# Exponentials of an attention over two score tiles at a time, with the score matmuls waiting by pairs

## The chip, the cores and the metric

The kernel runs on one core of a Trainium2 chip, as one launch. The metric is the device time of that launch in microseconds (us). Five engines take part, each with its own queue in program order: TensorE (PE; its weight loads are shown apart as PEld), VectorE (DVE), ScalarE (ACT), GpSimd (POOL) and the queue that issues DMAs (SP). They wait for each other by counters.

## The reference

Four layers run one after another on an image of 4 x 64 x 64 x 128. Only the first has to do with the change: two 3x3 convolutions, a gate, and a causal attention over the 4096 positions of each image with one set of 4-wide queries and keys and 16-wide values.

```
c1 = conv_same(elu(x), W1, b1);  c2 = conv_same(c1, W2, b2)
a, b = split(c2, 2);             c3 = a * sigmoid(b)
q, k, v = f @ Wq + bq, f @ Wk + bk, f @ Wv + bv          # f = c3 as (B, 4096, 128)
dot = (q . k) / scale - (1 - mask) * 1e10                # mask: strictly lower triangle
e = exp(dot - max(dot)) * mask
atten = (e / (sum(e) + 1e-10)) @ v
x = x + c3 + tile(atten, 8) @ W3 + b3
```

Layers 1 and 3 are an attention over positions in a fixed space, layer 2 a gated product with a layer norm. They follow the first layer in each image and are the same before and after.

## The kernel before

All engines loop over the four images (batches). The 4096 positions of an image are cut into 8 chunks of 512. The first layer runs in 11 steps, s = 0 to 10, and a step is a pipeline over chunks: in step s TensorE does the convolution taps of chunk s, the score tiles for the row maxima of chunk s-1, the exponential tiles of chunk c = s-2 and the output of chunk s-3. The order within a step is written out by hand: 27 slots, u = 0 to 26. A slot issues one tap of three matmuls (L298 to L300), then the score tiles that fall into it (L391), then the exponential tiles (L415). In steps 6 and 7 the taps end with slot 17, since no chunk is left for the first convolution, and steps 8 and 9 have no taps at all.

Chunk c has 4(c+1) exponential tiles, j = 0 to 4c+3, spread over slots 3 to 26: tile j holds the scores of 128 keys against the 512 queries of the chunk. TensorE writes it to one of two PSUM banks, bT for even j and bT+1 for odd j (L415, with one more matmul for the mask, L419, in the last four tiles). ScalarE takes the exponential of it into `prob`, eight slots of 128 x 512 (L795). After tile 4g+5 TensorE issues the weighted sums of group g, which are four matmuls over the tiles 4g to 4g+3 (`attend`, L431); the last group follows at the end of the step. From there a short chain goes over ScalarE (L831), VectorE (L1121) and TensorE (L439, L440 and three more) to the output of the chunk. `exp_tile` waits for `exp_done`, which ScalarE raises after each exponential: tile j >= 2 needs the exponential of tile j-2, the last reader of its bank.

Other work that the prediction speaks of: VectorE reduces each score tile to row maxima (L1058), and the two banks of those tiles are freed by it (`s_drained`). In slot 23 TensorE projects chunk s to queries and keys (L298 with c3h), for which ScalarE (L820) and GpSimd (L1316) prepare the operands; ScalarE copies the result (L823, L824). At slot 26 ScalarE copies the first convolution of chunk s+2 (L704), VectorE takes its low part (L915), and the next step begins with a transpose of x (L326) and of the maxima (L305).

Of the kernel before, what the change touches and what calls it, by code (L numbers as in the profile page):

```python
# [15 lines left out]
ACT = mybir.ActivationFunctionType  # L16
# [99 lines left out]
def build_program(nc, x, W1, b1, W2, b2, Wq, bq, Wk, bk, Wv, bv, W3, b3, gamma1,  # L116
                  Wleft, bleft, Wright, bright, Wgate, bgate, Weq, beq, Wout, bout, ln_scale, ln_bias, gamma3, out):
    ctx = ExitStack()
    with ctx:
# [173 lines left out]
        def _(pe):  # L293
# [107 lines left out]
            def exp_tile(c, j):  # L401

                e = exp_base(c) + j
                if j == 0:
                    pe.wait_ge(S["mrow_ready"], c + 1)
                    if c >= 1:
                        pe.wait_ge(S["den_added"], c)
                elif j == 1:
                    if c >= 1:
                        pe.wait_ge(S["z_copied"], c)  # L410
                else:
                    pe.wait_ge(S["exp_done"], e - 1)
                bank = bT + j % 2
                diag = j >= TILES * c
                last = mm(psum[:, bank, :], kop[:, j * P:(j + 1) * P], qop[:, c % 3, :], start=True, stop=not diag)  # L415
                if diag:
                    r = j - TILES * c
                    o = (TILES - 1 - r) * P
                    last = mm(psum[:, bank, :], identb[:], mask_k[:, o:o + CHUNK], start=False, stop=True)  # L419
                last.then_inc(S["t_filled"], 1)  # L420
# [253 lines left out]
        def _(act):  # L674
# [104 lines left out]
            with act.Fori(0, B) as b:  # L779
# [4 lines left out]
                for s in range(CHUNKS + 3):  # L784
                    ce = s - 2
                    for u in range(STEPS):
                        if valid(ce):
                            for j in share(4 * (ce + 1), u, STEPS, 3):
                                e = exp_base(ce) + j
                                if e == 0:  # L790
                                    act.wait_ge(S["out_left"], 1)
                                act.wait_ge(S["t_filled"], e + 1)
                                if e >= 8:
                                    act.wait_ge(S["pv_done"], (e - 8) // 4 + 1)
                                a(prob[:, e % 8], psum[:, bT + j % 2, :], ACT.Exp).then_inc(S["exp_done"], 1)  # L795
                        if u == 1 and valid(s - 3):
                            cy = s - 3
                            act.wait_ge(S["mh_mm"], cy + 1)
                            if cy >= 1:
                                act.wait_ge(S["y_ready"], cy)  # L800
                            a(zbuf[:], psum[:, bT + 1, :], ACT.Copy).then_inc(S["z_copied"], 1)
                        if u == 1 and s + 4 < CHUNKS:
                            elu_exp(s + 4)
                        if u == 0 and valid(ce):
                            act.wait_ge(S["s_filled"], score_base(s) + 1)
                            bank = bS + score_base(s) % 2
                            for g in (0, 2):
                                a(qop[g * G32:g * G32 + 1, ce % 3, :], psum[g * G32:g * G32 + 1, bank, :], ACT.Copy).then_inc(S["mrow_h"], 1)
                        if u == 5 and s + 4 < CHUNKS:
                            elu_high(s + 4)  # L810
                        if s < CHUNKS:
                            if u == 10:
                                act.wait_ge(S["gate_mm"], s + 1)
                                a(th[:], psum[:, bB, :], ACT.Tanh, scale=0.5, bias=bias[:, B2B:B2B + 1]).then_inc(S["th_ready"], 1)
                            if u == 18:
                                act.wait_ge(S["value_mm"], s + 1)
                                a(ah[:], psum[:, bC, :], ACT.Identity, scale=0.5, bias=bias[:, B2A:B2A + 1]).then_inc(S["ah_ready"], 1)
                            if u == 20:
                                act.wait_ge(S["c3_ready"], s + 1)
                                a(c3h[:], c3[:], ACT.Copy).then_inc(S["c3h_ready"], 1)  # L820
                            if u == 24:
                                act.wait_ge(S["qk_mm"], s + 1)
                                a(qop[:, s % 3, :], psum[:, bB, :], ACT.Identity, bias=bias[:, QB:QB + 1]).then_inc(S["qh_ready"], 1)  # L823
                                a(kop[:, s * CHUNK:(s + 1) * CHUNK], psum[:, bC, :], ACT.Identity, bias=bias[:, KB:KB + 1]).then_inc(S["kh_ready"], 1)  # L824
                            if u == 26 and s + 2 < CHUNKS:
                                c1_high(s + 2)
                    if valid(ce):
                        act.wait_ge(S["pv_done"], pv_base(ce + 1))
                        if ce >= 1:
                            act.wait_ge(S["mh_mm"], ce)  # L830
                        a(atth[:], psum[:, bP, :], ACT.Copy).then_inc(S["att_h"], 1)  # L831
# [583 lines left out]
```

## Time and profile before

| | |
|---|---|
| three runs | 3198.56, 3198.82, 3203.97 us |
| median | 3198.82 us |
| span of the profiled execution, first to last instruction | 3197.7 us |
| median less that span (what lies around it) | 1.1 us |
| TensorE busy | 2823.3 us, 88% of the span |
| VectorE, ScalarE, GpSimd busy | 47%, 43%, 18% |
| mean granted TensorE clock | 0.945 of full speed |
| exponentials of the attention (L795) | 576, of 597 ns each |

The profiled execution has no time of its own beside its span; the span lies 1.1 us below the median of the runs. A matmul's end is modelled and matmuls overlap, so that TensorE's busy time is an upper figure; the weight load of a matmul (PEld) is the event that waits when the matmul's operand or bank is not free. In the last batch step 6 runs from 2613.18 to 2649.73 us of the span, step 7 to 2689.73, step 8 to 2729.07 and step 9 to 2760.24.

### The profile page before, as it was taken

Reading aid. Unit: us, or ns where it says so; the run is one execution under the profiler, and the core shown is the slowest. Engines: PE = TensorE matmul, PEld = TensorE weight load, DVE = VectorE, ACT = ScalarE, POOL = GpSimd, SP = SyncE. Lnnn points to the kernel's source line nnn. Section 1 sums busy time; section 2 is a strip of 40 time slices with the busy share of each in tenths; the row PEclk is TensorE's granted clock in tenths of the full one; section 3 lists DMA queues with packets and bytes.
Section 4 is the critical chain, followed back from the end, with each engine's and each line's share of the span. In section 5 each row is a group of like instructions: output and inputs, shape, how many; then the busy total and the mean of one; then the engine's idle time right before and its main releaser. Section 6 shows DMA issues by size and latency. Waiting matters only on the chain.

```text
span 3197.7 us, 34362 instructions
## 1 busy us (share of the span) xinstructions
PE 2823.3 (88%) x12944; PEld 2068.0 (65%) x12984; DVE 1498.5 (47%) x2352; ACT 1372.4 (43%) x2469; POOL 572.7 (18%) x651
## 2 busy tenths in 40 slices
PE   5999789699899979969989997996998999799698
PEld 4765377578676537747767653774876765387577
DVE  2456433733255643373325564347342456424734
ACT  2334544444233454435423345544452334544444
POOL 1100021520111001061011000106111100110611
PEclk8999899899999989979999998997998999899899
DMA  2000000000000000000000000000000000000001
GB/s 58 1 1 1 1 1 1 1 1 27 27 1 1 1 1 1 1 1 1 27 27 1 1 1 1 1 1 1 1 27 28 1 1 1 1 1 1 1 1 40
DMA packets 43473, 22.74 MB, mean 7 GB/s; under 512 B 4768, under 2 KB 43296, under 8 KB 43296
## 3 DMA queue, kind: packets, MB, share of 16 engines
q1 hardware_dynamic: 43296, 20.39, 2.3%
q8 instruction: 110, 1.80, 0.2%
q14 instruction: 67, 0.55, 0.1%
HBM read 11.99 MB, written 8.39 MB: 6 GB/s over the span
## 4 chain that ended last, share of the span: by engine, by line
PE 73%; DVE 14%; ACT 5%; issue 3%; POOL 3%; SPq 1%; another core or an unknown queue 0%; DMA 0%; POOLq 0%; DVEq 0%; ACTq 0%
PE psum L298 19%; PE psum L299 18%; PE psum L300 18%; PE psum L415 5%; PE psum L431 4%; PE psum L391 3%; PE psum L551 2%; DVE mpart L1058 2%; PE psum L305 1%; ACT prob L795 1%; ACT kop L748 1%; DVE kop L1099 1%; DVE kop L991 1%; DVE rden L1069 1%; DVE prob L1174 1%
## 5 line engine op out<-in xcount | busy, mean ns | idle before, releaser
L991 DVE TENSOR_TENSOR kop<-res,kop 128x1024 fp32r<-128x1024 f32 x256 | 313.6, 1225 | 824.9 <-ACT kop L748 824.9
L795 ACT ACTIVATE prob<-psum 128x512 f32<-128x512 f32 x576 | 334.3, 597 | 501.0 <-PE psum L415 339.4
L1058 DVE TENSOR_REDUCE mpart<-psum 128x1 f32<-128x512 f32 (+2 forms) x576 | 359.9, 637 | 360.4 <-PE psum L391 359.0
L748 ACT ACTIVATE kop<-res 128x1024 fp32r<-128x1024 f32 x256 | 271.4, 1060 | 380.5 <-PE psum L300 379.3
L298 PE MATMUL psum<-kop,planes 128*128 128x512 f32 x1024 | 412.9, 403 | 10.4 <-issue 10.4
L300 PE MATMUL psum<-kop,planes 128*128 128x512 f32 x1024 | 406.5, 397 | 0.0
L299 PE MATMUL psum<-kop,planes 128*128 128x512 f32 x1024 | 405.9, 396 | 0.0
L298 PE MATMUL psum<-planes 128*128 128x512 f32 x640 | 266.4, 416 | 59.4 <-POOL planes L1255 30.4
L739 ACT ACTIVATE res<-psum 128x1024 f32<-128x1024 f32 x192 | 196.7, 1024 | 234.3 <-PE psum L300 221.2
L415 PE MATMUL psum<-qop,kop 128*128 128x512 f32 x576 | 252.5, 449 | 16.6 <-ACT prob L795 13.3
L299 PE MATMUL psum<-planes 128*128 128x512 f32 x640 | 257.7, 403 | 0.0
L300 PE MATMUL psum<-planes 128*128 128x512 f32 x640 | 255.7, 399 | 0.0
L391 PE MATMUL psum<-kop,qop 128*128 128x512 f32 (+2 forms) x576 | 239.5, 425 | 14.7 <-DVE mpart L1058 13.6
L298 PE MATMUL psum<-planes,w2h 128*128 128x512 f32 x576 | 237.6, 413 | 4.5 <-DVE planes L915 4.5
L299 PE MATMUL psum<-planes,w2h 128*128 128x512 f32 x576 | 232.9, 404 | 0.0
L300 PE MATMUL psum<-planes,w2l 128*128 128x512 f32 x576 | 232.8, 404 | 0.0
L298 PEld LDWEIGHTS psum<-kop,planes 128*128 128x128 f32 x1024 | 193.4, 189 | 55.2 <-issue 13.4
L300 PEld LDWEIGHTS psum<-kop,planes 128*128 128x128 f32 x1024 | 192.7, 188 | 46.7
L299 PEld LDWEIGHTS psum<-kop,planes 128*128 128x128 f32 x1024 | 192.6, 188 | 41.7
L415 PEld LDWEIGHTS psum<-qop,kop 128*128 128x128 f32 x576 | 110.9, 196 | 155.3 <-ACT prob L795 85.6
L1264 POOL COPY kept_exps<-res 128x512 f32<-128x512 f32 x128 | 82.3, 643 | 656.7 <-ACT res L739 656.7
L298 PEld LDWEIGHTS psum<-planes 128*128 128x128 f32 x640 | 124.2, 194 | 93.1 <-issue 50.4
(230 smaller groups left out, 4629.9 us busy)
## 6 DMA issues: line engine op xcount, KB each, us to landing
xin<-in_x SPq DMA_DIRECT2D x36, 256.0 KB, 3.8
out_x<-prob SPq DMA_DIRECT2D x32, 256.0 KB, 2.8
prob<-in_L_conv_W SPq DMA_DIRECT2D x1, 1152.0 KB, 7.4
res<-in_L_conv_W SPq DMA_DIRECT2D x1, 576.0 KB, 4.5
res<-in_L_conv_W SPq DMA_DIRECT2D x4, 64.0 KB
res<-in_L_conv_Wq SPq DMA_DIRECT2D x4, 2.0 KB
res<-in_L_conv_Wk SPq DMA_DIRECT2D x4, 2.0 KB
bias<-in_L_conv_bq SPq DMA_DIRECT2D x4, 0.0 KB
```

What stands on the lines that cost most here:

```text
L298: mm(o, wh, xh, start=start, stop=False)
L299: mm(o, wh, xl, start=False, stop=False)
L300: return mm(o, wl, xh, start=False, stop=stop)
L391: mm(psum[:, bank, 0:width], qop[:, c % 3, t * P:(t + 1) * P], kop[:, kc * CHUNK:kc * CHUNK + width], start=not diag, stop=True, skip_grou ...
L415: last = mm(psum[:, bank, :], kop[:, j * P:(j + 1) * P], qop[:, c % 3, :], start=True, stop=not diag)
L431: last = mm(psum[q * G32:(q + 1) * G32, bP, :], vaug[:, j, :], prob[:, (exp_base(c) + j) % 8, :], start=g == 0, stop=g == c, tile_position ...
L739: a(pexp[:, j % 2], psum[:, pair:pair + 2, :], ACT.Copy if mirrored[0] else ACT.Exp, accum_out=zsum[:, ih, j:j + 1]).then_inc(S["p_ready"], 1)
L748: a(Ph[:, j % 2], pexp[:, j % 2], ACT.Copy).then_inc(S["ph_ready"], 1)
L795: a(prob[:, e % 8], psum[:, bT + j % 2, :], ACT.Exp).then_inc(S["exp_done"], 1)
L991: tt(Pl[:, j % 2], pexp[:, j % 2], Ph[:, j % 2].bitcast(F32), ALU.subtract).then_inc(S["pl_ready"], 1)
L1058: nc.vector.tensor_reduce(mpart[:, t, kc:kc + 1], psum[:, bS + n % 2, 0:width], AX.X, ALU.max).then_inc(S["s_drained"], 1)
L1264: nc.gpsimd.tensor_copy(store[KEPT[j // TILES, 2 * ih + q]][j % TILES], pexp[:, j % 2, q * CHUNK:(q + 1) * CHUNK]).then_inc(S["kept"], 1)
```

## The change

ScalarE takes both banks in one instruction. An even tile no longer has an exponential; at the odd tile one instruction reads 128 x 1024 from bT and bT+1 and writes two slots of `prob`, and it raises `exp_done` by two. TensorE's wait goes with it: an even tile, and tile 0 of a chunk, waits until all exponentials ahead of it are done, and an odd tile waits for none.

```
                     if c >= 1:
                         pe.wait_ge(S["den_added"], c)
+                    if e >= 1:
+                        pe.wait_ge(S["exp_done"], e)
                 elif j == 1:
                     if c >= 1:
                         pe.wait_ge(S["z_copied"], c)
-                else:
-                    pe.wait_ge(S["exp_done"], e - 1)
+                elif j % 2 == 0:
+                    pe.wait_ge(S["exp_done"], e)
                 bank = bT + j % 2
...
+                                if j % 2 == 0:
+                                    continue
                                 act.wait_ge(S["t_filled"], e + 1)
-                                if e >= 8:
-                                    act.wait_ge(S["pv_done"], (e - 8) // 4 + 1)
-                                a(prob[:, e % 8], psum[:, bT + j % 2, :], ACT.Exp).then_inc(S["exp_done"], 1)
+                                if e >= 9:
+                                    act.wait_ge(S["pv_done"], (e - 9) // 4 + 1)
+                                a(prob[:, (e - 1) % 8:(e - 1) % 8 + 2], psum[:, bT:bT + 2, :], ACT.Exp).then_inc(S["exp_done"], 2)
```

The edit shifts line numbers by a few: L415 becomes L417, L431 becomes L433, L795 becomes L799, L823 becomes L827. The order of instructions on TensorE is the same; what differs is which of them wait. In step 7, tiles 2 and 3 stand in TensorE's queue as follows before:

```order
L415 MATMUL psum<-qop,kop 128x512 [waits exp_done]
L298 MATMUL psum<-planes,w2h 128x512
L299 MATMUL psum<-planes,w2h 128x512
L300 MATMUL psum<-planes,w2l 128x512
L391 MATMUL psum<-kop,qop 128x512 [waits s_drained]
L415 MATMUL psum<-qop,kop 128x512 [waits exp_done]
```

And after, at the same place:

```order
L417 MATMUL psum<-qop,kop 128x512 [waits exp_done]
L298 MATMUL psum<-planes,w2h 128x512
L299 MATMUL psum<-planes,w2h 128x512
L300 MATMUL psum<-planes,w2l 128x512
L391 MATMUL psum<-kop,qop 128x512 [waits s_drained]
L417 MATMUL psum<-qop,kop 128x512
```

The even tile's wait is for the exponential of the tile just before it, where it was for the one two back; the odd tile's wait is gone. At the start of step 9, where TensorE has nothing but exponential tiles and weighted sums, its queue before is:

```order
L415 MATMUL psum<-qop,kop 128x512 [waits z_copied]
L415 MATMUL psum<-qop,kop 128x512 [waits exp_done] x4
L431 MATMUL psum<-prob,vaug 32x512 [waits exp_done,att_l,v_ready]
L431 MATMUL psum<-prob,vaug 32x512 x3
L415 MATMUL psum<-qop,kop 128x512 [waits exp_done] x4
```

And after:

```order
L417 MATMUL psum<-qop,kop 128x512 [waits z_copied]
L417 MATMUL psum<-qop,kop 128x512 [waits exp_done]
L417 MATMUL psum<-qop,kop 128x512
L417 MATMUL psum<-qop,kop 128x512 [waits exp_done]
L417 MATMUL psum<-qop,kop 128x512
L433 MATMUL psum<-prob,vaug 32x512 [waits exp_done,att_l,v_ready]
L433 MATMUL psum<-prob,vaug 32x512 x3
L417 MATMUL psum<-qop,kop 128x512 [waits exp_done]
```

Four tiles between two groups of weighted sums are now two pairs, each with one wait at its head. On ScalarE the number of exponentials halves. Around the projection of step 5 its queue before is:

```order
L820 ACTIVATE c3h<-c 128x512 [waits c3_ready]
L795 ACTIVATE prob<-psum 128x512 [waits pv_done,t_filled] x2
L823 ACTIVATE qop<-psum,bias 128x512 [waits qk_mm]
L824 ACTIVATE kop<-psum,bias 128x512
L795 ACTIVATE prob<-psum 128x512 [waits pv_done,t_filled] x2
L704 ACTIVATE planes<-psum,bias 128x8x64 [waits c1_mm]
```

And after:

```order
L824 ACTIVATE c3h<-c 128x512 [waits c3_ready]
L799 ACTIVATE prob<-psum 128x1024 [waits pv_done,t_filled]
L827 ACTIVATE qop<-psum,bias 128x512 [waits qk_mm]
L828 ACTIVATE kop<-psum,bias 128x512
L799 ACTIVATE prob<-psum 128x1024 [waits pv_done,t_filled]
L706 ACTIVATE planes<-psum,bias 128x8x64 [waits c1_mm]
```

What stood behind the second of two short exponentials stands behind one long one, which starts when the second of its tiles is there.

## Rows read from the trace of the kernel before

**Rows 1.** The page: the span, and the engines on the chain that ended last.

```profile
span 3197.7 us, 34362 instructions
...
PE 73%; DVE 14%; ACT 5%; issue 3%; POOL 3%; SPq 1%; another core or an unknown queue 0%; DMA 0%; POOLq 0%; DVEq 0%; ACTq 0%
```

**Rows 2.** Steps 7 to 9, last batch: start:end, length, busy PE, PEld, DVE, ACT, POOL, clock.

```profile
2649.73:2689.73 40.00, 38.29 (x185) 23.64 (x186) 26.83 (x43) 18.72 (x32) 3.89 (x3) 1.00 0.00 1
2689.73:2729.07 39.34, 34.97 (x136) 15.29 (x133) 26.04 (x42) 18.53 (x32) 1.31 (x1) 0.83 0.00 1
2729.07:2760.24 31.17, 24.06 (x112) 8.29 (x109) 6.84 (x9) 20.31 (x37) 1.32 (x1) 1.00 0.00 1
```

**Rows 3.** The page, costliest groups: name, form, count | busy us, mean ns | idle before, releaser.

```profile
L795 ACT ACTIVATE prob<-psum 128x512 f32<-128x512 f32 x576 | 334.3, 597 | 501.0 <-PE psum L415 339.4
...
L739 ACT ACTIVATE res<-psum 128x1024 f32<-128x1024 f32 x192 | 196.7, 1024 | 234.3 <-PE psum L300 221.2
```

**Rows 4.** Timeline of step 9, last batch: start us, us, engine, line [idle before <-releaser].

```profile
2732.72 0.30 PEld L415 LDWEIGHTS psum<-qop,kop 128*128 128x128 f32 x2 [1.15 <-issue]
...
2740.10 0.30 PEld L415 LDWEIGHTS psum<-qop,kop 128*128 128x128 f32 x2 [0.84 <-ACT prob L795]
2740.10 0.73 PE L415 MATMUL psum<-qop,kop 128*128 128x512 f32 x2
2740.64 2.27 ACT L795 ACTIVATE prob<-psum 128x512 f32<-128x512 f32 x4 [0.83 <-PE psum L415]
2741.29 0.19 PEld L415 LDWEIGHTS psum<-qop,kop 128*128 128x128 f32 x1 [0.89 <-ACT prob L795]
...
2742.21 1.07 PE L431 MATMUL psum<-prob,vaug 128*32 128x512 f32 x8
2743.20 0.30 PEld L415 LDWEIGHTS psum<-qop,kop 128*128 128x128 f32 x2 [0.84 <-ACT prob L795]
...
2756.60 1.09 ACT L795 ACTIVATE prob<-psum 128x512 f32<-128x512 f32 x2 [1.05 <-PE psum L419]
```

**Rows 5.** Timeline of steps 6 and 7 under convolution taps: first and last of seven places.

```profile
2620.04 0.39 PE L415 MATMUL psum<-qop,kop 128*128 128x512 f32 x1
...
2620.47 0.60 ACT L795 ACTIVATE prob<-psum 128x512 f32<-128x512 f32 x1 [0.58 <-PE psum L415]
...
2620.98 0.19 PEld L415 LDWEIGHTS psum<-qop,kop 128*128 128x128 f32 x1
...
2672.14 0.60 ACT L795 ACTIVATE prob<-psum 128x512 f32<-128x512 f32 x1 [0.57 <-PE psum L415]
...
2672.67 0.19 PEld L415 LDWEIGHTS psum<-qop,kop 128*128 128x128 f32 x1
```

**Rows 6.** Timeline of step 7 after the taps: matmul of tile 19, load of tile 20.

```profile
2679.97 0.40 PE L415 MATMUL psum<-qop,kop 128*128 128x512 f32 x1
...
2680.59 0.19 PEld L415 LDWEIGHTS psum<-qop,kop 128*128 128x128 f32 x1 [0.43 <-ACT prob L795]
```

**Rows 7.** Timeline of step 6 at its end: the projection, and the next step's maxima.

```profile
2642.22 0.47 PE L298 MATMUL psum<-c3h,sqh 128*128 128x512 f32 x1 [0.91 <-POOL c3l L1316]
...
2649.73 0.65 PE L305 MATMUL psum<-ident,mneg 128*128 128x128 f32 x4 [0.69 <-DVE mneg L1118]
```

**Rows 8.** Step 8: timeline of tile 10 and of the last exponentials; one row of waits.

```profile
2709.70 0.50 PE L415 MATMUL psum<-qop,kop 128*128 128x512 f32 x1
...
2726.94 1.09 ACT L795 ACTIVATE prob<-psum 128x512 f32<-128x512 f32 x2 [1.91 <-PE psum L419]
...
PEld psum L391 <- DVE mpart L1058: 8.5, 13, 1.2
```

**Rows 9.** Timeline at the end of step 2: ScalarE copy, then TensorE's wait.

```profile
2502.06 0.68 ACT L704 ACTIVATE planes<-psum,bias 128x512 fp32r<-128x512 f32 x1
...
2503.67 0.63 PE L326 MATMUL psum<-ident,xin 128*128 128x128 f32 x4 [0.30 <-DVE planes L915]
```

**Rows 10.** Timeline of step 8: weighted sums while the granted clock was at half.

```profile
2702.23 1.94 PE L431 MATMUL psum<-prob,vaug 128*32 128x512 f32 x8
```

## The prediction, made before the changed kernel ran

> **What bounds the kernel now.** I read the page first, then the stretches of single steps, then the timeline of the steps that hold the attention. The chain that ended last runs on TensorE for 73% of the span, on VectorE for 14% and on ScalarE for 5% [rows 1]. So a change to ScalarE's work counts only where TensorE waits for ScalarE, and I looked for those places by step. In step 7 TensorE is busy 38.29 of 40.00 us: it streams taps, and the exponentials run beside them. In step 8 it is busy 34.97 of 39.34 us at a granted clock of 0.83, with VectorE busy 26.04. In step 9 it is busy 24.06 of 31.17 us and ScalarE 20.31 [rows 2]. Step 9 is thus a chain between two engines, and the timeline shows its links: four tiles and one group of weighted sums repeat every 3.10 us (2740.10 to 2743.20). The weight load of tile three of the four starts at 2741.29, 0.05 us after the first exponential has ended (2740.64 + 0.597), and it had waited 0.89 us for it [rows 3, 4]. While ScalarE reads one bank, TensorE fills the other; that is the overlap on which this step rests.
>
> **The change, part by part.** *ScalarE's own time.* 576 exponentials of 597 ns become 288 of 128x1024. No such exponential is in the trace; the nearest row is a 128x1024 activation from PSUM to f32 in SBUF, 1024 ns [rows 3]. I take that. A pair saves 1.194 - 1.024 = 0.17 us of ScalarE's time at most, and back to back, where four run in 2.27 us [rows 4], 2 x 0.567 - 1.024 = 0.11 us. No edit adds an instruction or moves a DMA.
>
> *The wait.* An even tile now waits for the exponential of the pair just before it, and behind it in TensorE's queue stands everything else: taps, score tiles for VectorE, the projection. Both banks are read at once, so nothing of the next pair is filled in that time. From the moment when the odd tile's matmul ends to the earliest weight load of the next even tile it takes 0.04 (2620.43 to 2620.47 [rows 5]) + 1.02 + 0.05 = 1.11 us.
>
> *Step 9.* Two matmuls of a pair are done 0.73 us after the first weight load [rows 4], so a pair takes 0.73 + 1.11 = 1.84 us. The weighted sums, which delay the next load by 0.99 us (2742.21 to 2743.20 [rows 4]), now fall into the wait of a pair and cost nothing there; should they outlast it, they would cost up to 0.99 us a group. A chunk of 32 tiles is 16 pairs, 29.4 us, less the last 0.05, plus a second matmul for the mask in four tiles. One matmul more in a row costs 0.23 us (0.73 for two, 0.50 for one [rows 4, 8]), so 0.9. That is 30.3 us from the first load to the last exponential. Now it is 2732.72 to 2757.69 (the last row of the group, 2756.60 + 1.09), 25.0 us [rows 4]. **+5.3 us a batch.**
>
> *Steps 6 and 7 under taps.* Where two slots in a row hold an odd and an even tile, one slot of matmuls lies between them and now covers the old wait. The exponential of the odd tile starts at 2620.47, so the new one would end and release at 2621.54, and the load of the next tile is at 2620.98: it comes 0.56 us too early. At the last such place it is 0.54 us (2672.14 + 1.07 against 2672.67). There are seven places, three in step 6 and four in step 7; between the others stand the weighted sums, which cover the wait [rows 5]. TensorE is busy throughout, so they are paid in full: **+1.6 and +2.2 us.** In steps 2 to 5 the tiles are further apart and I count none.
>
> *Steps 6 and 7 without taps.* In step 7 tile 19 ends at 2680.37, so tile 20 could load at 2681.48 and not at 2680.59 [rows 6]: **+0.9**, with the projection right behind it. In step 6 the like wait lies ahead of a projection that waits 0.91 us for GpSimd anyway [rows 7]; I count nothing, or 0.9 if that cover is gone.
>
> *Step 8.* From tile 10 to the last exponential 18 tiles take 2709.70 to 2728.03, 18.3 us [rows 8]. By pairs, with a score tile between the two of most pairs, they take 9 x (1.84 + 0.23) + 0.9 for the masks = 19.5: **+1.2**. The first ten tiles run partly at half clock and wait for VectorE: its reductions hold up the score tiles 8.5 us in this step [rows 8], and a later exponential tile gives VectorE that time. By the sums of rows 5 made at each tile the wait there is up to 2.9 us; nothing if VectorE hides it. I take **0.7**.
>
> *Ends of steps.* The last pair ends 1.024 - 0.597 = 0.43 us later than the last tile does. In step 2 ScalarE's copy L704 starts right when that exponential ends, and TensorE then waits for what VectorE makes of it [rows 9]: +0.43. In steps 6 and 7 a pair stands ahead of the copies L823 and L824, from which VectorE comes to the maxima, and TensorE waits for these 0.69 us [rows 7]: +0.43 each. In steps 3 to 5 the copies move by up to 0.43 either way; I take nothing. **+1.3.**
>
> The sum is 5.3 + 1.6 + 2.2 + 0.9 + 1.9 + 1.3 = 13.2 us a batch, 53 us for four. The span was 3197.7 [rows 1] and the median of the runs 3198.8, 1.1 above it, so the forecast is 3198.8 + 53 = **3252 us**, 1.7% slower.
>
> The Trainium skill speaks against this change in Perfetto Trace Analysis, section Matmuls: matmul groups should rotate through PSUM banks so that the evacuation of one overlaps the matmuls of the next. The rows of step 9 agree with it, with 3.10 us for four tiles now. By the rule alone each of the 288 pairs would lay its whole exponential bare, 288 x 1.02 = 294 us as an estimate; by the rows only the part that neither taps nor weighted sums cover, which is the sum above.
>
> **The rivals.** *ScalarE bounds steps 8 and 9, and the larger instruction makes it faster.* Then 30 pairs a batch give back 0.17 us each: 5 us, 20 in all, 3178 us. For it speaks that ScalarE is the busiest engine but one in step 9; against it, that ScalarE idles 0.83 us ahead of each group there, waiting for a matmul [rows 2, 4]. It decides only if a pair's matmuls can be issued before the earlier exponential has ended, and they can't. The skill has the rule behind it (Perfetto Trace Analysis, section Optimizing Scalar/DVE Operations): grouping into larger operations improves throughput if the engine is saturated; the same section says that breaking instructions up may help where it is not saturated and leaves bubbles elsewhere. Chance 3%.
>
> *The waits hide* behind VectorE's and GpSimd's: then the time stays. Step 9 speaks against it, since neither of them has work there that TensorE waits for within the tiles. 3%.
>
> *Nothing is absorbed.* Made at each of the 256 even tiles that follow a pair, the sum of rows 5 gives 86.9 us of waits in all; with 0.43 us at the end of each of 32 chunks that is 100 us and 3299 us. For it: TensorE is in order, so each wait delays all behind it. Against: the waits for VectorE and GpSimd in rows 7 and 8, and the wait for odd tiles that falls away in step 9. 10%.
>
> *The clock falls in step 9.* The granted clock is 1.00 there now, and 0.83 in step 8, where TensorE also has gaps [rows 2]. With longer gaps step 9 could drop to half. Then the weighted sums take 1.94 us in place of 1.07 [rows 4, 10], a factor of 1.8, and the other matmuls likewise: a pair takes 0.73 x 1.8 + 1.11 = 2.4 us, and one with the sums about 1.1 + 1.9 = 3.0, so that eight groups take 43 us and not 29: 55 us more in four batches, 3307; at half clock for a fifth of the step, 11 us more. 16%. A page of the skill, TensorE: Matmul & The Clock Gate, section A second HAM failure mode: psum-queue depth-cycling, tells of a kernel whose clock swung between its two levels because of short gaps between groups of matmuls; no run here shows yet whether these gaps do that.
>
> **Numbers.** The forecast has 68%. Below it the sum of what is surest is 5.3 + 3.8 + 0.4 - 1.3 (steps 3 to 5 all to the good) = 8.2 us a batch, 33 in all, 3232 us. Above, 3299 takes in all waits and nearly all of a fallen clock. A measurement of this kernel can tell about 0.2% from no change: faster 3%, same 3%, slower 94%.
>
> **What would show it.** L799 at 288 x 1.02 us; in step 9 two pairs in 3.68 us where four tiles took 3.10, with ScalarE idle 0.82 us ahead of each pair; TensorE's wait for ScalarE at even tiles near 0.55 us under taps in steps 6 and 7, and none in steps 2 to 5; step 9 near 36.5 us, step 7 near 43.5, step 8 near 41.7, step 6 near 38.6. I am wrong if an exponential of 1024 takes other than 1.02 us, if VectorE's waits in step 8 grow with TensorE's, or if the clock in steps 8 and 9 changes level.

## The result, and the profile after

The changed kernel takes 3284.26 us, the median of four runs (3278.27 to 3285.09), against 3201.39 us for four runs of the kernel before on the same chip. The ratio is 1.0254, 95% interval 1.0239 to 1.0268: slower by 83 us. The forecast was 3252, with a range of 3232 to 3299. So the sign and the range held, and the likeliest value was 32 us too low. The profiled execution took 3285.09 us, its span 3283.3.

The page of the changed kernel: the span, the engines on the chain that ended last, and three of the costliest groups (name, form, count | busy us, mean ns | idle before, releaser).

```profile
span 3283.3 us, 33818 instructions
...
PE 71%; DVE 13%; ACT 8%; issue 4%; POOL 3%; SPq 1%; another core or an unknown queue 0%; DMA 0%; ACTq 0%; POOLq 0%; DVEq 0%
...
L799 ACT ACTIVATE prob<-psum 128x1024 f32<-128x1024 f32 x288 | 295.0, 1024 | 572.3 <-PE psum L417 379.3
...
L417 PE MATMUL psum<-qop,kop 128*128 128x512 f32 x576 | 256.3, 466 | 76.1 <-ACT prob L799 72.8
...
L417 PEld LDWEIGHTS psum<-qop,kop 128*128 128x128 f32 x576 | 110.0, 201 | 234.6 <-ACT prob L799 196.9
```

ScalarE works less: 288 x 1024 ns are 295.0 us, where 576 x 597 ns took 334.3 [rows 3]. Its share of the chain that ended last still rises from 5% [rows 1] to 8%, because TensorE now waits 76.1 us ahead of the exponential tiles' matmuls, 72.8 of them for the exponentials, where it waited 16.6 before. That is the shape of the loss: a less busy engine, waited for longer.

Steps 7 to 9 of the last batch, one row each, cut at the same matmuls as in [rows 2] (start:end, length, busy PE, PEld, DVE, ACT, POOL, granted clock, then the DMAs' share and GB/s):

```profile
2715.20:2758.80 43.60, 39.28 (x184) 23.36 (x185) 26.98 (x43) 16.89 (x20) 3.88 (x3) 1.00 0.00 1
2758.80:2802.47 43.67, 34.84 (x136) 15.40 (x133) 26.32 (x42) 16.70 (x18) 1.31 (x1) 0.85 0.00 1
2802.47:2843.74 41.27, 26.95 (x113) 8.79 (x110) 6.84 (x9) 19.29 (x21) 1.31 (x1) 0.83 0.00 0
```

Step 7 grew from 40.00 to 43.60 us, step 8 from 39.34 to 43.67, step 9 from 31.17 to 41.27 [rows 2]. The forecast had 43.5, 41.7 and 36.5. In step 9 of this batch the granted clock is 0.83, and it was 1.00.

**Step 9 at full clock.** Timeline of the changed kernel, four tiles of step 9, last batch:

```profile
2821.37 0.73 PE L417 MATMUL psum<-qop,kop 128*128 128x512 f32 x2 [1.16 <-ACT prob L799]
2822.03 0.16 PEld L433 LDWEIGHTS psum<-prob,vaug 128*32 128x32 f32 x8 [0.36 <-issue]
2822.03 1.07 PE L433 MATMUL psum<-prob,vaug 128*32 128x512 f32 x8
2822.19 1.02 ACT L799 ACTIVATE prob<-psum 128x1024 f32<-128x1024 f32 x1 [0.87 <-PE psum L417]
2823.26 0.30 PEld L417 LDWEIGHTS psum<-qop,kop 128*128 128x128 f32 x2 [1.08 <-ACT prob L799]
2823.26 0.73 PE L417 MATMUL psum<-qop,kop 128*128 128x512 f32 x2 [0.17 <-ACT prob L799]
2824.08 1.02 ACT L799 ACTIVATE prob<-psum 128x1024 f32<-128x1024 f32 x1 [0.87 <-PE psum L417]
2825.16 0.30 PEld L417 LDWEIGHTS psum<-qop,kop 128*128 128x128 f32 x2 [1.60 <-ACT prob L799]
```

Read from load to load: 2821.37, 2823.26, 2825.16, so 1.89 and 1.90 us a pair, 3.79 for the four tiles that took 3.10 before [rows 4]. The links are 0.73 us of matmuls, 0.09 until the exponential starts (2822.10 to 2822.19), 1.02 for it, 0.05 to the next load. The forecast had 0.04 for the second link and so 1.84. The two engines take turns: ScalarE idles 0.87 us ahead of each exponential, TensorE 1.16 us where no weighted sums fill the wait and 0.17 where they do.

**Step 9 at half clock.** Stretches of the same step from its first load on, then the matmuls of its first pairs:

```profile
2806.10:2813.10 7.00, 4.67 (x14) 1.48 (x14) 4.02 (x5) 3.07 (x3) 1.31 (x1) 0.52 0.00 0
2813.10:2820.10 7.00, 5.84 (x18) 1.71 (x14) 0.00 (x0) 2.05 (x2) 0.00 (x0) 0.51 0.00 0
2820.10:2827.10 7.00, 4.34 (x24) 1.25 (x23) 0.00 (x0) 4.09 (x4) 0.00 (x0) 1.00 0.00 0
```

```profile
2806.11 0.99 PE L417 MATMUL psum<-qop,kop 128*128 128x512 f32 x2 [0.72 <-issue]
2808.26 1.22 PE L417 MATMUL psum<-qop,kop 128*128 128x512 f32 x2 [1.16 <-ACT prob L799]
2810.64 1.22 PE L417 MATMUL psum<-qop,kop 128*128 128x512 f32 x2 [1.16 <-ACT prob L799]
2813.66 1.22 PE L417 MATMUL psum<-qop,kop 128*128 128x512 f32 x2
```

For 14 us the clock stands at its lower level, 1.2 GHz; a pair without sums takes 2.38 us (2808.26 to 2810.64) and one with sums 3.02 (2810.64 to 2813.66), where the forecast's rival had 2.4 and 3.0. The first six pairs take 15.26 us (2806.11 to 2821.37); at 1.895 they would take 11.37. So the clock costs 3.9 us in this batch. Such a stretch is there in each of the four batches (12.0 us of half clock in the mean), and before there were two short ones, of 3.4 and 6.8 us in the first two batches (2.6 in the mean).

**Under the taps.** Timeline of step 7: loads of tiles 1 and 2, and between them the exponential for which tile 2 waits:

```profile
2721.16 0.19 PEld L417 LDWEIGHTS psum<-qop,kop 128*128 128x128 f32 x1
...
2721.88 1.02 ACT L799 ACTIVATE prob<-psum 128x1024 f32<-128x1024 f32 x1 [3.50 <-PE psum L417]
...
2722.95 0.19 PEld L417 LDWEIGHTS psum<-qop,kop 128*128 128x128 f32 x1 [0.65 <-ACT prob L799]
```

From tile 1 to tile 2 it takes 1.79 us, against 1.19 for these two tiles before: 0.60 us, where 0.55 was forecast. At the seven places of the last batch the difference is 0.48 to 0.61 us.

**Step 8.** Weight loads of the step, last batch, of the kernel before and of the changed one (count | busy us, mean ns | idle before, releasers), then ScalarE's timeline of the changed one:

```profile
L415 PEld LDWEIGHTS psum<-qop,kop 128*128 128x128 f32 x28 | 6.3, 224 | 7.5 <-issue 4.2 <-ACT prob L795 2.9
```

```profile
L391 PEld LDWEIGHTS psum<-kop,qop 128*128 128x128 f32 x32 | 7.0, 219 | 8.5 <-DVE mpart L1062 8.0
L417 PEld LDWEIGHTS psum<-qop,kop 128*128 128x128 f32 x28 | 6.0, 216 | 12.4 <-ACT prob L799 11.9
```

```profile
2778.03 1.02 ACT L799 ACTIVATE prob<-psum 128x1024 f32<-128x1024 f32 x1 [1.10 <-PE psum L417]
2780.99 1.02 ACT L799 ACTIVATE prob<-psum 128x1024 f32<-128x1024 f32 x1 [1.93 <-PE psum L417]
2782.88 1.02 ACT L799 ACTIVATE prob<-psum 128x1024 f32<-128x1024 f32 x1 [0.87 <-PE psum L417]
2785.25 1.02 ACT L799 ACTIVATE prob<-psum 128x1024 f32<-128x1024 f32 x1 [1.34 <-PE psum L417]
...
2800.40 1.02 ACT L799 ACTIVATE prob<-psum 128x1024 f32<-128x1024 f32 x1 [1.93 <-PE psum L421]
```

The loads' wait for ScalarE rises from 2.9 to 11.9 us, and the score tiles' wait for VectorE goes from 8.5 [rows 8] only to 8.0. Almost nothing is absorbed. The last nine pair intervals take 22.37 us (2778.03 to 2800.40), 2.49 each, where the forecast laid the last nine pairs end to end at 2.07, 2.17 with the masks. The rows show why: only a pair with neither sums ahead of it nor a score tile between its two tiles takes 1.89 (2780.99 to 2782.88). Ahead of the next, sums and score tiles last longer than the exponential, 2.37 us, and where a score tile also waits for VectorE, an interval is near 3 us (2.96 from 2778.03 to 2780.99). The clock is not the cause here: step 8 has a stretch at half clock in both kernels, 8.5 us in the mean before and 8.0 after.

### The profile page after: what moved, and what is told of

Read it like the earlier page. It is cut to its first block, busy times and chain, and to the rows that moved or that the text cites. A ratio compares the mean times of both kernels' runs of the same rounds, so it can differ in the third digit from the quotient of the medians.

```text
span 3283.3 us, 33818 instructions
## 1 busy us (share of the span) xinstructions
PE 2842.4 (87%) x12944; PEld 2069.3 (63%) x12984; DVE 1501.8 (46%) x2352; ACT 1337.1 (41%) x2181; POOL 572.7 (17%) x651
## 4 chain that ended last, share of the span: by engine, by line
PE 71%; DVE 13%; ACT 8%; issue 4%; POOL 3%; SPq 1%; another core or an unknown queue 0%; DMA 0%; ACTq 0%; POOLq 0%; DVEq 0%
PE psum L298 18%; PE psum L299 17%; PE psum L300 17%; PE psum L417 6%; ACT prob L799 4%; PE psum L433 3%; PE psum L391 3%; PE psum L553 2%; PE psum L305 1%; DVE mpart L1062 1%; ACT kop L750 1%; DVE kop L1103 1%; DVE kop L995 1%; DVE prob L1178 1%; DVE planes L919 1%
## 5 line engine op out<-in xcount | busy, mean ns | idle before, releaser
L799 ACT ACTIVATE prob<-psum 128x1024 f32<-128x1024 f32 x288 | 295.0, 1024 | 572.3 <-PE psum L417 379.3
L417 PE MATMUL psum<-qop,kop 128*128 128x512 f32 x576 | 256.3, 466 | 76.1 <-ACT prob L799 72.8
L741 ACT ACTIVATE res<-psum 128x1024 f32<-128x1024 f32 x192 | 196.7, 1024 | 236.2 <-PE psum L300 223.1
L417 PEld LDWEIGHTS psum<-qop,kop 128*128 128x128 f32 x576 | 110.0, 201 | 234.6 <-ACT prob L799 196.9
```

The lines of the kernel that those rows point to most:

```text
L741: a(pexp[:, j % 2], psum[:, pair:pair + 2, :], ACT.Copy if mirrored[0] else ACT.Exp, accum_out=zsum[:, ih, j:j + 1]).then_inc(S["p_ready"], 1)
L799: a(prob[:, (e - 1) % 8:(e - 1) % 8 + 2], psum[:, bT:bT + 2, :], ACT.Exp).then_inc(S["exp_done"], 2)
```

## The experiments

The theory after this comparison: the loss is lost overlap. A pair is released as a whole, and its first tile's exponential starts only behind its second tile's matmul; with one pair of banks TensorE and ScalarE then take turns, and in step 9 the clock stands low for longer as well. The rivals: the wide instruction itself is slow; the clock alone; the loss is spread evenly over all pairs; or the waits in early steps are made up later. Each experiment was timed against the kernel before on the same chip. The table has the medians, the ratio to before with its 95% interval, and from one trace each the mean lengths of four steps (from the first exponential tile's weight load of a chunk to that of the next, for step 9 to the load of the attention's output behind it), and the mean time at half clock in step 9.

| kernel | us | ratio | step 6 | step 7 | step 8 | step 9 | half clock |
|---|---|---|---|---|---|---|---|
| before | 3201.39 | 1 | 35.9 | 39.5 | 38.4 | 28.3 | 2.6 |
| after | 3284.26 | 1.0254 (1.0239 to 1.0268) | 38.3 | 42.7 | 42.6 | 37.2 | 12.0 |
| narrow, waits alone | 3229.5 | 1.0097 (1.0081 to 1.0113) | 36.3 | 39.7 | 39.4 | 31.8 | 5.2 |
| narrow, issued late | 3288.3 | 1.0267 (1.0251 to 1.0282) | 38.4 | 43.4 | 43.1 | 37.5 | 12.0 |
| change in chunk 7 alone | 3235.56 | 1.0104 (1.0088 to 1.012) | 35.9 | 39.8 | 38.0 | 37.1 | 11.2 |
| in chunk 6 alone | 3219.33 | 1.006 (1.0047 to 1.0074) | 35.9 | 39.6 | 43.6 | 28.9 | 3.4 |
| in chunks 0 to 5 alone | 3224.01 | 1.0081 (1.0068 to 1.0095) | 38.3 | 43.4 | 37.6 | 27.9 | 0.9 |
| waits filled | 3268.85 | 1.0214 (1.02 to 1.0228) | 38.3 | 42.6 | 43.4 | 33.7 | 0.2 |
| two pairs of banks | 3218.51 | 1.0069 (1.0053 to 1.0086) | 38.3 | 43.4 | 37.9 | 26.1 | 0.0 |
| tiles together | 3267.76 | 1.0222 (1.0207 to 1.0238) | 36.4 | 40.9 | 43.1 | 35.5 | 5.2 |
| both of these | 3204.44 | 1.002 (1.001 to 1.0029) | 36.3 | 42.0 | 37.5 | 26.1 | 0.1 |
| narrow, four banks | 3176.17 | 0.9935 (0.9922 to 0.9947) | 35.9 | 39.4 | 36.9 | 24.2 | 0.0 |
| the same, later sums | 3165.72 | 0.9893 (0.9878 to 0.9908) | 35.9 | 39.8 | 36.2 | 20.2 | 0.9 |
| wide in chunks 6, 7 on two pairs, later sums | 3162.5 | 0.9878 (0.9863 to 0.9893) | 35.9 | 40.1 | 36.9 | 21.3 | 0.0 |

(Where tiles are issued together, a chunk's first load stands one slot later, so those two rows' steps are cut at slightly other places.)

### The waits alone, and the place alone

The first kernel is before with the waits of after; the second is after with each wide exponential put back as two narrow ones at the same place.

```
 # waits alone: before, with
+                    if e >= 1:
+                        pe.wait_ge(S["exp_done"], e)
...
-                else:
-                    pe.wait_ge(S["exp_done"], e - 1)
+                elif j % 2 == 0:
+                    pe.wait_ge(S["exp_done"], e)
```

> The kernel before with its 576 narrow exponentials, but an even tile waits for both exponentials of the pair before it and an odd tile for none. Theory (the lost overlap costs): in step 9 a pair takes 0.50 + 0.04 + 0.60 + 0.57 + 0.05 = 1.76 us from load to load, against 1.55 before and 1.90 after, 3.4 us a batch; under the taps the seven waits are about 0.1 us each and not 0.55, 1.0 us; step 8 about half of its 4.2 us; up to 4 us if the clock falls in step 9 as after. 6.5 to 10.5 us a batch, so 3227 to 3243 us, likeliest 3235, against about 3201 before. Rival (the wide instruction costs, not the wait): as before, 3195 to 3208.

```
 # narrow, issued late: after, with
-    a(prob[:, (e - 1) % 8:(e - 1) % 8 + 2], psum[:, bT:bT + 2, :], ACT.Exp).then_inc(S["exp_done"], 2)
+    for k in range(2):
+        a(prob[:, (e - 1 + k) % 8], psum[:, bT + k, :], ACT.Exp).then_inc(S["exp_done"], 1)
```

> The changed kernel with each wide exponential put back as two narrow ones, both issued where the wide one stood, behind the odd tile: waits, place and order as after, only the width of the instruction as before. Theory (two thirds of the loss come from the first tile's exponential standing behind the second tile's matmul, a third from the pair's wait, nothing from the width): a pair of step 9 takes 0.73 + 0.04 + 1.08 + 0.05 = 1.90 us at full clock, as after; 3280 to 3292 us, likeliest 3286. Rival (the wide instruction itself is slower to start or to release): as the kernel with narrow exponentials and the pair's wait, 3230, or at most half way, 3257.

Timeline of step 9 with the waits alone, then with narrow exponentials issued late:

```profile
2767.70 0.73 PE L417 MATMUL psum<-qop,kop 128*128 128x512 f32 x2 [0.94 <-ACT prob L797]
2768.23 1.08 ACT L797 ACTIVATE prob<-psum 128x512 f32<-128x512 f32 x2 [0.59 <-PE psum L417]
...
2769.37 0.73 PE L417 MATMUL psum<-qop,kop 128*128 128x512 f32 x2
```

```profile
2824.96 0.73 PE L417 MATMUL psum<-qop,kop 128*128 128x512 f32 x2 [1.17 <-ACT prob L800]
2825.74 1.08 ACT L800 ACTIVATE prob<-psum 128x512 f32<-128x512 f32 x2 [0.82 <-PE psum L417]
2826.87 0.30 PEld L417 LDWEIGHTS psum<-qop,kop 128*128 128x128 f32 x2 [1.09 <-ACT prob L800]
```

With the waits alone a pair takes 1.67 us: the first exponential starts 0.53 us after the load, while the second matmul still runs. Issued late it starts 0.78 us after the load, and a pair takes 1.91 us, as after. The times follow: 3229.5, within the expected 3227 to 3243, and 3288.3 against 3284.26 after. So the width of the instruction costs nothing that the times show; a rival falls. Of the loss of 83 us, the pair's wait with early exponentials makes 29 (35%), and the rest comes with the first tile's exponential standing behind the second tile's matmul. The expectation for the waits alone had not said what makes this second part, and its 1.76 us a pair was 0.09 too long, since two narrow exponentials in a row took 1.08 and not 1.17 us.

### The change by chunks

In all three, the new waits and the wide exponential stand under a condition on the chunk; the other chunks keep the code of before.

```
 # c == 7; likewise c == 6, and c <= 5
+                    if e >= 1 and c == 7:
+                        pe.wait_ge(S["exp_done"], e)
...
+                elif not (c == 7):
+                    pe.wait_ge(S["exp_done"], e - 1)
+                elif j % 2 == 0:
+                    pe.wait_ge(S["exp_done"], e)
```

> The change in chunk 7 (step 9) alone; all other chunks as before. Theory: step 9 loses all that it loses after, 8.9 us a batch (about 5 at full clock and 4 of half clock), steps 2 to 8 nothing: 3237 us. If the clock's fall in step 9 begins with the long wait at the end of step 8, which is now as short as before, step 9 stays at full clock and loses 5: 3221. Rival (the even loss of all steps, 83 us in proportion to the 288 pairs, 16 of 72 a batch): 3219 with 1.2 us more in every step's place, which the step's own length would contradict: step 9 from 28.3 to 32.9 at full clock in the first case, to 37.2 in the theory's.

> The change in chunk 6 (step 8) alone, all other chunks as before. Theory (step 8 loses 4.2 us a batch by its own waits, and step 9's clock falls by the waits of step 9): step 8 at 42.6, step 9 at 28.3: 17 us more than before, 3216. By the sum on record (1.9 a batch) 3207. If the long wait at the end of step 8 is what lets the clock fall in step 9: step 9 at 30 or more, 3224 or above.

> The change in chunks 0 to 5 (steps 2 to 7) alone, chunks 6 and 7 as before. Theory: step 6 +2.4, step 7 +3.2 and steps 2 to 5 +0.6 us a batch, 6.2 in all, steps 8 and 9 as before and step 9 at full clock: 3226 us. Rival (the waits under taps are made up later, since VectorE has slack there): 3201 to 3208. Rival (the loss comes only from the steps without taps): 3201.

The three cost 34.9, 17.7 and 23.3 us over their own runs of before, 76 together, against 83 for the whole change; the 7 us between them lie within the intervals. Each stretch pays for itself, and nothing is made up later: with chunks 0 to 5 alone the two steps behind them stay as short as before (37.6 and 27.9). An even loss is out too, as chunk 7 has 16 of 72 pairs and 46% of the sum of the parts. Two results bear on the clock: with chunk 7 alone the end of step 8 is as before, and step 9 still has 11.2 us of half clock; with chunk 6 alone step 8 ends in the longer wait, and step 9 has 3.4. So the long half clock goes with the waits of step 9 itself, and one branch of the expectation for chunk 7 alone, 3221, is out. The fall as such needs no new wait in step 9: with chunk 6 alone the clock falls in every batch, 2.5 to 3.2 us behind step 9's first load, and before it falls in two of the four batches, 0.4 and 2.7 us behind that load. There it is back after 3.4 or 6.8 us; with the new waits it stays down for 10 to 17 us in seven of the eight batches of these two kernels (after, and chunk 7 alone). Step 8 with chunk 6 alone has one batch with 17 us of half clock; the other three grew by 4.5 us.

### The clock

```
+            def fill(n):
+                for _ in range(n):
+                    mm(psum[:, bB, :], identb[:], mask_k[:, 0:CHUNK], start=True, stop=True)
...
                                 exp_tile(ce, j)
+                                if ce == 7 and j < 31 and (j == 1 or j % 4 == 3):
+                                    fill(4)
```

(and fill(4), fill(3), fill(2) ahead of the last sums of step 8, ahead of and behind the attention's output of step 9)

> The changed kernel with idle TensorE time filled: 4 matmuls of constants into a bank that nobody reads stand before the last weighted sums of step 8 and after tiles 1, 3, 7, ... 27 of chunk 7, 3 before the attention's output of step 9 and 2 after it. They fit into the waits that the trace shows (1.16, 0.86 and 0.72 us; a matmul in a row takes 0.23). Theory (4 us a batch of the loss is half clock in step 9): no half-clock stretch in step 9, 33.2 us from its first load to the load after it and not 37.2: 16 us less than after, 3268. Rival (the clock falls for another reason, or costs nothing since ScalarE's instruction sets the pair): 3280 to 3290, step 9 37 us.

Stretches of step 9 with the waits filled, last batch (columns as above):

```profile
2793.90:2800.90 7.00, 6.21 (x28) 2.28 (x28) 4.07 (x5) 3.54 (x4) 1.33 (x1) 1.00 0.00 0
2800.90:2807.90 7.00, 6.10 (x31) 1.94 (x30) 0.00 (x0) 3.62 (x4) 0.00 (x0) 1.00 0.00 0
```

The clock stays at 1.00, its upper level of 2.4 GHz, and step 9 takes 33.7 us against 37.2. The kernel takes 3268.85 us, 15.4 less than after, where 16 was expected, although it issues more matmuls. (Step 8's 43.4 has one batch with 17 us of half clock; in the other three it is 42.7, as after.) So of step 9's 8.9 us a batch the clock is 3.5 to 4 and the turns of the two engines are 5.4.

### A second pair of banks, tiles together, and both

```
 # a second pair of banks
+        def pair_bank(c, j):
+            return bB if c >= 6 and j // 2 % 2 else bT
...
-                    pe.wait_ge(S["exp_done"], e)
+                    pe.wait_ge(S["exp_done"], e - 2 if c >= 6 else e)
-                bank = bT + j % 2
+                bank = pair_bank(c, j) + j % 2
```

> The changed kernel with a second pair of banks in chunks 6 and 7: pairs go in turn into the two banks that it has and into the two that the convolution's second stage leaves free from step 8 on, so a pair waits for the exponential of the pair before the last. Theory (the loss in steps 8 and 9 is the overlap that one pair of banks forbids, not the wide instruction): ScalarE runs back to back, about 2.1 us for four tiles, TensorE needs 4 x 0.23 + 0.99 = 1.9, so step 9 takes 20 us in place of 37.2, step 8 38 in place of 42.6; steps 2 to 7 as after: 87 us less than after, 3197. Rival (the wide instruction is itself slow, or its output in pairs holds the weighted sums back): step 9 at 34 or more, over 3260.

```
 # tiles together
-                                if j >= 6 and j % 4 == 2:
-                                    attend(ce, (j - 6) // 4)
+                                if j % 2 == 0:
+                                    continue
+                                if j >= 7 and j % 4 == 3:
+                                    attend(ce, (j - 7) // 4)
+                                exp_tile(ce, j - 1)
                                 exp_tile(ce, j)
```

> The changed kernel with both tiles of a pair issued together in the odd tile's slot, one pair of banks. Theory (the stalls of steps 6 and 7 come from the even tile standing one slot behind the odd one, with one tap between): two taps, 2.4 us, now cover the 1.11 us that a pair waits, so the seven stalls go: step 6 from 38.3 to 36.3, step 7 from 42.7 to 40.5, step 8 between 0 and 2 us less, step 9 as after: 4 to 6 us a batch, 3260 to 3268, likeliest 3264. Rival (issued later, the odd end delays the exponential, so the weighted sums wait and the stall only moves): 3280 or more.

> Both edits: the second pair of banks in chunks 6 and 7, and the tiles of a pair issued together. Theory: the gains lie in different steps and add up, 3197 less 16: 3181, faster than before by 0.6%. Rival (in step 8 VectorE's maxima bound the step, and pairs issued together hold a maximum's score tile back): step 8 above 39, 3190 to 3200.

Timeline of step 9 with a second pair of banks:

```profile
2762.73 1.07 PE L436 MATMUL psum<-prob,vaug 128*32 128x512 f32 x8 [0.70 <-ACT prob L802]
2763.72 0.76 PEld L420 LDWEIGHTS psum<-qop,kop 128*128 128x128 f32 x4 [0.84 <-ACT prob L802]
...
2764.54 1.94 ACT L802 ACTIVATE prob<-psum 128x1024 f32<-128x1024 f32 x2 [0.95 <-issue]
2765.62 0.16 PEld L436 LDWEIGHTS psum<-prob,vaug 128*32 128x32 f32 x8 [1.13 <-ACT prob L802]
```

The second pair of banks takes back all but 20 of the 83 us (3218.51 against 3198.40 for before on the same chip), most of it in step 9 (37.2 to 26.1), and step 8 returns to 37.9. The direction is as expected, the size missed by 21 us: four tiles take 2.89 us (2762.73 to 2765.62), not 2.1. A new wait shows: the weighted sums wait 0.70 us for the exponential of a pair that was issued only just ahead of them. Tiles together brought 16.5 us, in the expected 3260 to 3268 (3267.76), but not only from steps 6 and 7, as expected: step 9, expected as after, is 1.7 us shorter with 5.2 us of half clock in place of 12.0, so part of the gain is the clock. Step 8 gave nothing. With both, the kernel is at 3204.44, 14.1 below the second pair of banks alone (16 expected), so the gain of the tiles together is there beside the second pair of banks too; the kernel does not reach the expected 3181, mostly for the 21 us already missed.

### The same banks for narrow exponentials, and the sums later

```
 # narrow, four banks: before, with
-                    pe.wait_ge(S["exp_done"], e - 1)
+                    pe.wait_ge(S["exp_done"], max(e - 3, exp_base(c)) if c >= 6 else e - 1)
-                bank = bT + j % 2
+                bank = tile_bank(c, j)
...
+        def tile_bank(c, j):
+            return (bB if c >= 6 and j // 2 % 2 else bT) + j % 2
```

> The kernel before with its narrow exponentials and waits for single tiles, but four banks in chunks 6 and 7 (the same two more), so a tile waits for the exponential four tiles back. Theory (banks set the pace of step 9, not the instruction's width): ScalarE back to back takes 4 x 0.57 = 2.27 us for four tiles, so step 9 takes 20.5 us in place of 28.3, step 8 about 1 less: 35 us less than before, 3166, and faster than the version with wide exponentials. Rival (the instruction's width sets step 9): step 9 stays near 28, 3200.

```
 # later sums
-                                if j >= 6 and j % 4 == 2:
-                                    attend(ce, (j - 6) // 4)
+                                late = 2 if ce >= 6 else 0
+                                if j >= 6 + late and (j - late) % 4 == 2:
+                                    attend(ce, (j - late - 6) // 4)
...
+                        if ce >= 6:
+                            attend(ce, ce - 1)
                         attend(ce, ce)
```

The last kernel has the later sums too, with the condition c >= 6 on the wide exponentials and the pairs' waits, and pair_bank from above.

> The version with narrow exponentials and four banks in chunks 6 and 7, and in these chunks the weighted sums of a group stand two tiles later in TensorE's order. In the version before it four tiles of step 9 take 2.67 us, of which TensorE waits 0.48 ahead of the sums for an exponential issued only just before. Theory (banks and order set the pace): that wait goes, four tiles take about 2.05 to 2.2 us, step 9 3 us shorter with the last sums bared, step 8 even: 12 us less than 3176, 3164. Rival (the sums only wait in another place): 3176.

> Wide exponentials in chunks 6 and 7 alone, on two pairs of banks and with the weighted sums two tiles later; narrow ones on one pair of banks in chunks 0 to 5, as before. Theory (the wide instruction costs nothing where a second pair of banks keeps both engines going): four tiles of step 9 take about 2.05 us in place of 2.90 with the sums where they were, steps 2 to 7 as before: 3160 to 3168, as fast as the narrow version with the same order. Rival (the wide instruction itself is slower in this place): step 9 above 24, over 3176.

Timeline of step 9 with narrow exponentials on four banks, then the same with later sums, then the last kernel of the table:

```profile
2719.28 1.06 PE L434 MATMUL psum<-prob,vaug 128*32 128x512 f32 x8 [0.48 <-ACT prob L798]
2720.27 0.76 PEld L418 LDWEIGHTS psum<-qop,kop 128*128 128x128 f32 x4 [0.84 <-ACT prob L798]
...
2720.81 2.07 ACT L798 ACTIVATE prob<-psum 128x512 f32<-128x512 f32 x4 [0.60 <-PE psum L418]
2721.95 0.16 PEld L434 LDWEIGHTS psum<-prob,vaug 128*32 128x32 f32 x8 [0.92 <-ACT prob L798]
```

```profile
2708.45 1.07 PE L434 MATMUL psum<-prob,vaug 128*32 128x512 f32 x8
...
2710.57 1.07 PE L434 MATMUL psum<-prob,vaug 128*32 128x512 f32 x8
```

```profile
2712.08 1.06 PE L438 MATMUL psum<-prob,vaug 128*32 128x512 f32 x8
...
2714.43 1.07 PE L438 MATMUL psum<-prob,vaug 128*32 128x512 f32 x8
2715.42 1.19 PE L422 MATMUL psum<-qop,kop 128*128 128x512 f32 x4
2716.24 1.94 ACT L813 ACTIVATE prob<-psum 128x1024 f32<-128x1024 f32 x2 [0.41 <-PE psum L422]
2716.54 1.07 PE L438 MATMUL psum<-prob,vaug 128*32 128x512 f32 x8
```

Narrow exponentials on four banks beat the kernel before by 22 us (3176.17 against 3198.40 on the same chip), though 3166 was expected: four tiles take 2.67 us, with 0.48 of them the sums' wait, the same new wait as with pairs. Two tiles later in the order the sums find their exponentials done, or nearly so: four tiles take 2.12 us with narrow exponentials (2708.45 to 2710.57), and 2.35 and 2.11 in turn with wide ones in the last kernel (2712.08 to 2714.43 to 2716.54). There TensorE is busy 16.72 of the 17.00 us from 2705 to 2722. The times are 3165.72 (3164 expected) and 3162.5 (3160 to 3168 expected). Their intervals overlap, so the times can't tell wide and narrow apart here. Both beat the kernel before, by 1.1% and 1.2%. In the traces the wide version's steps 8 and 9 are the longer ones, 36.9 and 21.3 us against 36.2 and 20.2; what makes up for it lies outside the attention's steps (2082.7 against 2091.1 us) and is not explained. So the wide instruction gains nothing that shows here, and that it costs nothing even with a second pair of banks is not shown.

## Why the prediction was right, and where its sizes were off

**Right: the mechanism and where it bites.** The exponential took 1024 ns, the duration borrowed from another activation of the same shape [rows 3]. The seven waits under the taps were 0.48 to 0.61 us where 0.55 was forecast; step 6 grew by 2.4 us (2.0 forecast with its end) and step 7 by 3.2 (3.5). Steps 2 to 5 grew by 0.6 us in all, 0.4 forecast. The cover named for step 6 also held: a wait of 0.93 us ahead of an exponential tile now takes the place of the projection's wait for GpSimd [rows 7], which is gone from the trace. The rival that ScalarE bounds steps 8 and 9 fell for the reason given, as a pair's matmuls are issued only when the earlier exponential has ended; the rival that the waits hide fell too. The rival that nothing is absorbed, at 3299, came nearer to the measured time than the forecast did. But its sum, made step by step in the trace of the kernel before, has 3.9, 3.8, 5.4 and 8.6 us for steps 6 to 9, with 0.43 at the end of every step besides, and those steps grew by 2.4, 3.2, 4.2 and, at full clock, 5.4. It is near for a part that it doesn't hold, the clock. So the range held by its upper bound, which came from two rivals, as much as by the sum: of the change of 83 us the sum had 53.

**Off: the clock in step 9.** The sum had step 9 at full clock, and the fall stood beside it as a rival of 16%, with 11 us for a fifth of the step. It came in every batch, for 12 us in the mean of 37, and cost 3.5 to 4 us a batch, some 15 in all by the filled kernel. By the prediction's own list of signs (that the clock in steps 8 and 9 changes level) it was wrong here. It had read the clock of the last batch alone; in the first two the clock stood at half for 3.4 and 6.8 us in step 9 already before the change. What TensorE did before it fell: in the last batch it was busy 3.36 of the 6.00 us from 2800 on, with waits of 1.16, 0.86 and 0.72 us at the turn from step 8 to step 9, ahead of any wait between two pairs of step 9. The page of the Trainium skill, TensorE: Matmul & The Clock Gate, section A second HAM failure mode: psum-queue depth-cycling, tells of a kernel whose clock swung between its levels because of short idle times between groups of matmuls. The runs here agree with it: with the idle times filled the half clock in step 9 went from 12.0 to 0.2 us. After 2820 the clock was at full again with the same waits of 1.16 us, so those alone don't hold it down; what ends the low stretch is open.

**Off: step 8.** Forecast +1.9 us a batch, measured +4.2, and +4.5 with chunk 6 changed alone, in the three batches without the long half clock. Two parts of the term failed. Nine pairs were laid end to end at 2.07 us (2.17 with the masks), which takes every pair to be limited by its own turn; they took 2.49, because sums and score tiles between the tiles of a pair outlast the exponential and are then paid beside it. And VectorE's waits were to give some back; they gave 0.5 of 8.5 us.

**Off: two small links.** The start of the exponential behind the matmul is 0.09 us and not 0.04, 16 x 0.05 = 0.8 us a batch in step 9. The ends of the steps, +1.3, did not show: step 2 did not grow, and the maxima's wait at the start of step 7 went from 0.69 [rows 7] to 0.74, not up by 0.43.

Together, in the profiled executions: the forecast's 53 us, 14 more for step 9 (8.9 against 5.3, four times), 9 more for step 8, 77 in the attention's steps with the rest evening out, and 8.8 us outside of these stretches (2088.3 to 2097.1). These 8.8 were not predicted and don't repeat: with narrow exponentials issued late, where all waits are as after, the same time is 2089.9. They stay unexplained.

The Trainium skill's rule from Perfetto Trace Analysis, section Matmuls, that groups of matmuls should rotate through banks so that one's evacuation overlaps the next, holds here in both directions: taking the rotation away cost 2.5%, and giving it more banks gained 0.65%, with later sums 1.1%. The Trainium skill's section Optimizing Scalar/DVE Operations on the same page says that breaking instructions up may let work finish sooner where ScalarE isn't saturated but leaves bubbles elsewhere. The runs agree, with a limit: two narrow exponentials in place of one helped only where the first could start early (3229.5 against 3288.3).

## What to carry to other kernels

Merging two instructions that read PSUM merges two releases and two starts: price the wait from the last matmul of the pair to the next load, and the first tile's lost head start, and ask which bank can be filled meanwhile; if none, the engines take turns. With another pair of banks and the consumer moved further behind, the times here could not tell the merged instruction from the narrow ones, and these two moves were worth more than its width. When a wait is added to TensorE, look at the clock of that stretch in every batch, and try filling the wait before arguing about it.

## What the runs showed of the hardware that was not expected

Two narrow 128x512 exponentials in a row took 1.08 us and four 2.07, so 0.52 us each, and two wide ones in a row, for the same four tiles, 1.94: a saving of 6%, less than the 14% between 2 x 597 and 1024 ns for single ones. The wide exponential started 0.09 us after the pair's last matmul ended (2822.10 to 2822.19), two narrow ones at the same place 0.05 us after (2825.69 to 2825.74). The matmuls that nobody reads, put into waits, left two pairs of step 9 at 3.79 us (2801.51 to 2805.30 in the filled kernel, as after), and with them the clock stayed at its upper level there, 0.2 us of half clock in place of 12.0.
